# Graph stage of a GNN and mixture-of-experts kernel: four TensorE passes a tile in place of five, masks by ScalarE

## The chip, the cores and the metric

The kernel runs on one NeuronCore of a Trainium2 chip. TensorE (PE, with its weight loads as PEld), VectorE (DVE), ScalarE (ACT), GpSimd (POOL) and SyncE (SP) run side by side and wait for each other through semaphores; SP and POOL issue the DMAs. The metric is the device time of one execution in microseconds (us), lower is better. The kernel before takes 1105.47 us (median of three runs, 1104.73 to 1106.76).

## The reference, cut to what matters

The input `x` has 4096 rows of 256 and `adj` is 4096 x 4096, mostly zeros, with nonnegative entries. With c = layernorm(x):

```
mask = adj > 0
head = mask / max(sqrt(sum(mask * mask, axis=-1)), 1e-12)   # one scale s for each row
inc  = adj + head
x    = x + (inc @ c) / sum(inc, axis=-1)
x    = x + ffn(layernorm(x))      # router, top 2 of 8 experts, 256 -> 1024 -> 256, relu
```

Everything is float32 in the reference. The kernel keeps the precision by splitting each operand of a product into a high half and a low half (f16) and by adding the products that matter.

## The kernel before, in words

**The graph stage.** The rows of `adj` are worked off in 32 tiles of 128 rows, two tiles to a pair. For a tile, `adj` (transposed, so that its 4096 columns lie along partitions in 32 blocks) is the stationary operand, 128 x 128 at a time, and c is the moving operand, 256 columns and one column of constants (257), which gives the row sums. A tile comes in two halves ("units") of 16 blocks, 1 MB each, into four buffers. ACT makes the f16 high half of a unit (`make_high`, line 531), DVE the mask (`make_mask`, line 704) and the f16 low half (`make_low`, line 708). c lies in SBUF as `ch` and `cl` (high and low). PE does five matmuls for each block (lines 994 to 998), 160 for a tile:

- high x ch, high x cl and low x ch into one PSUM bank of the tile,
- mask x ch and mask x cl into another, unscaled.

After a tile, ACT copies both banks to `sums` (line 547). For a pair, DVE works out the scale s of each row by eleven small instructions (`rsqrt`, lines 672 to 677, called at 723), adds s times the mask's sums to the others (725), divides (729), adds x (733), normalizes (737 to 749), and the result is stored, transposed on PE (`turn`, 1007) and sent through the router (1018). DVE picks two experts for each row (`route`, lines 767 to 790) and the place in the expert's list (`list_places`, 795 to 804); `ranks` (1025 to 1029) on PE counts. POOL writes a row's places into a table in HBM by indirect DMAs (line 453), four for a pair. Meanwhile one eighth of an expert's weights is split into halves each tile (ACT line 540, DVE line 714); those of experts 4 to 7 go to HBM and come back when the graph's buffers are free.

**Order.** Each engine has its own program, written out by hand; the loops over pairs are loops of the machine (`Fori`). Ahead of them stand the loads of x, the layernorm of all x (ACT 518, DVE 686 to 697 and 830), `ch` (ACT 525) and `cl` (three quarters by POOL, line 445, one by DVE, line 850). SP loads a unit's buffer again once DVE has made the low half from it (line 301).

**The expert stage.** After the last pair the lists are finished, SP reads them back (line 393), POOL gathers rows by token (476), and PE multiplies 39 tiles of 256 rows by an expert's weights (1066 to 1068, 1095 to 1097). The change does not touch it, but for where the weights of experts 2 and 3 come from.

Of the kernel before, what the change touches and what calls it, by code (L numbers as in the profile page):

```python
# [20 lines left out]
P = 128  # L21
# [10 lines left out]
NPAIR = NT // 2  # L32
UJ = NT // 2
# [4 lines left out]
RSQRT_BITS = 0x5F3759DF  # L38
# [9 lines left out]
HE = E // 2  # L48
HM = 2 * HE
# [3 lines left out]
LAST = (TILES - 1) // 2  # L53

# [11 lines left out]
def moe_gnn_kernel(nc, x, adj_u, w_all, b1_t, b2_r, rw_t, out):  # L66


    with ExitStack() as ctx:
# [17 lines left out]
        lower = Wf[:, 0:HE * EW]  # L87
        upper = Wf[:, HE * EW:E * EW]

        xall = lower[:, 0:2 * NT * D].bitcast(F32).rearrange("p (t d) -> p t d", t=NT)
# [3 lines left out]
        for _ in range(6):  # L96
            parts.append(upper[:, at:at + UNIT])
            at += UNIT
        high, low, mask = parts[0:2], parts[2:4], parts[4:6]
        mask = [m.bitcast(BF16) for m in mask]  # L100

        pads = upper[:, at:at + 4 * PADQ].bitcast(I32).rearrange("p (q w) -> p q w", w=2)
# [8 lines left out]
        def region(n, dt):  # L111
# [21 lines left out]
        xt = sb("xt", [P, 2, D])  # L133
        x1t = sb("x1t", [P, 2, D])
# [3 lines left out]
        sums = sb("sums", [P, 2, 2, SX])  # L138
# [10 lines left out]
        var = sb("var", [P, NT])  # L149
        newton = sb("newton", [P, NT])  # L150
        hscale = sb("hscale", [P, 2])
        rec = sb("rec", [P, 2])
# [5 lines left out]
        z = sb("z", [P, 2, E])  # L158
        ez = sb("ez", [P, 2, E])
        prob = sb("prob", [P, 2, E])  # L160
        prob2 = sb("prob2", [P, 2, E])
        eq = sb("eq", [P, 2, E])
        oh = sb("oh", [P, 2, 2, E])
        sel = sb("sel", [P, 2, E], BF16)
        mx = sb("mx", [P, 2])
        m1 = sb("m1", [P, 2])
        m2 = sb("m2", [P, 2])
        km = sb("km", [P, 2])
        sm = sb("sm", [P, 2])
        gates = sb("gates", [P, K, 2])  # L170
        count = sb("count", [P, E])
        pos = sb("pos", [P, 2, E])
        place = sb("place", [P, 2, 2, E])
        slots = sb("slots", [P, 2, 2], I32)
        entry = sb("entry", [P, 2, 2, 2], I32)
# [8 lines left out]
            num[:, :, :].rearrange("p u d -> p (u d)"), sums[:, :, :, :].rearrange("p u s d -> p (u s d)")))  # L184
# [12 lines left out]
        acc = [PS[:, 2 * u:2 * u + 2, :] for u in range(2)]  # L197
        turned = PS[:, 4, :]
        logits = PS[:, 6, 0:2 * E].rearrange("p (u e) -> p u e", u=2)
        rank = PS[:, 7, 0:2 * E].rearrange("p (u e) -> p u e", u=2)  # L200
        total = PS[:, 7, 2 * E:3 * E]
# [25 lines left out]
        high_ready = sem("high_ready")  # L227
        mask_ready = sem("mask_ready")
        low_ready = sem("low_ready")
        unit_done = sem("unit_done")  # L230
        sums_ready = sem("sums_ready")
# [44 lines left out]
        def split_parts(i, v, upper_half):  # L276

            if upper_half:
                return stage_h[:, v, :], stage_l[:, v, :]
            return tuple(W_mats[:, bass.ds(i, 1), h, v * CH:(v + 1) * CH].rearrange("p a n -> p (a n)")  # L280
                         for h in range(2))

        def pairs(eng, body, *phases):

            body(0)
            body(1)
            for first, last in phases or [(2, NPAIR)]:
                with eng.Fori(first, last) as i:
                    body(i)

        def at_least(i, n):

            return not isinstance(i, int) or i >= n
# [5 lines left out]
        def _(sp):  # L299
            def load_unit(i, k):  # L300
                sp.dma_start(adj_sb[:, k, :],
                             adj_u[bass.ds(i, 1), k].rearrange("a p n -> p (a n)")).then_inc(adj_in[k], 16)

            def load_x(i):
                sp.dma_start(xt[:, :, :], x[bass.ds(i * 2 * P, 2 * P), :].rearrange("(u p) d -> p u d", u=2)
                             ).then_inc(x_in, 16)

            def load_w(c, v):

                sp.dma_start(stage[:, v, :], w_all[:, bass.ds(c * CH, CH)]).then_inc(wchunk_in[v], 16)  # L310

            def store_rows(i):
                rows = bass.ds(i * 2 * P, 2 * P)
                wait(sp, rows_low_ready, i + 1)
                sp.dma_start(xn_rows[rows, :].rearrange("(u p) d -> p u d", u=2),
                             xnt_hl[:, :, :]).then_inc(rows_out, 16)
                sp.dma_start(out[rows, :].rearrange("(u p) d -> p u d", u=2),
                             x1t[:, :, :]).then_inc(rows_out, 16)

            x_v = x.rearrange("(t p) d -> p t d", p=P)  # L320
            for g in range(LNG):
                sp.dma_start(xall[:, g * LNT:(g + 1) * LNT, :],
                             x_v[:, g * LNT:(g + 1) * LNT, :]).then_inc(x_all_in[g], 16)
                if g == 1:
                    load_unit(0, 0)
            for k in range(1, 4):
                load_unit(0, k)
# [4 lines left out]
            for v in range(2):  # L332
                load_w(v, v)
# [7 lines left out]
            def store_split(i, v):  # L341

                to = w_split.rearrange("p e (m h n) -> p (e m) h n", m=2, h=2)
                for h, part in enumerate((stage_h, stage_l)):
                    sp.dma_start(to[:, bass.ds(i - HM, 1), h, v * CH:(v + 1) * CH].rearrange("p a n -> p (a n)"),
                                 part[:, v, :]).then_inc(wsplit_out[v], 16)

            def load_expert(e):


                for v in range(2):
                    sp.wait_ge(wsplit_out[v], 32 * (2 * (e - HE) + 2))
# [6 lines left out]
            def body(i, more=True, upper_half=False):  # L359

                for k in range(4):
                    if more:
                        wait(sp, low_ready, 4 * i + k + 1)
                        load_unit(i + 1, k)
                    if k == 3 and at_least(i, 1):
                        store_rows(i - 1)
                        load_x(i)
                    if not more and k in (1, 3):
                        wait(sp, low_ready, 4 * i + k + 1)
                        load_expert(HE + k // 2)  # L370
                    if k in (1, 3):
                        v = k // 2
                        wait(sp, wlow_ready, 2 * i + v + 1)
                        if upper_half:
                            store_split(i, v)
                        if more:
                            load_w(2 * (i + 1) + v, v)

            body(0)
            body(1)  # L380
            with sp.Fori(2, HM) as i:
                body(i)
            with sp.Fori(HM, NPAIR - 1) as i:
                body(i, upper_half=True)
            sp.wait_ge(w_in, W_LOADED * HE)
            body(NPAIR - 1, more=False, upper_half=True)
# [12 lines left out]
            sp.wait_ge(table_put, 16 * (4 * NPAIR + 1))  # L399
# [6 lines left out]
            sp.wait_ge(unit_done, 2 * NT)  # L406
# [7 lines left out]
        def _(pool):  # L414
# [11 lines left out]
            pool.iota(entry[:, :, :, 0], [[0, 2], [P, 2]], base=-2 * P, channel_multiplier=1).then_inc(consts, 1)  # L426
# [15 lines left out]
            for g in range(LNG - 1):  # L442
                pool.wait_ge(ch_ready, g + 1)
                sl = slice(g * LNT, (g + 1) * LNT)
                pool.tensor_tensor(cl[:, sl, :], xall[:, sl, :], ch[:, sl, 0:D],
                                   ALU.subtract).then_inc(cl_ready, 1)

            def scatter(i):

                waits_apart(pool, (slots_ready, i + 1), (table_put, 16))  # L450
                for c in range(2):
                    for u in range(2):
# [4 lines left out]
            with pool.Fori(2, HM) as i:  # L457
                scatter(i - 2)

            pool.wait_ge(wlow_ready, 2 * HM)  # L460
            for e in range(HE):
                pool.memset(mark[:, e:e + 1], 0.0).then_inc(w_in, W_LOADED)
            with pool.Fori(HM, NPAIR) as i:
                scatter(i - 2)
            scatter(NPAIR - 2)
            scatter(NPAIR - 1)
# [46 lines left out]
        def _(act):  # L513
# [13 lines left out]
            def make_high(i, k):  # L527
                n = 4 * i + k
                wait(act, adj_in[k], 16 * (i + 1))
# [3 lines left out]
            def weight_high(i, v, upper_half):  # L533

                wait(act, wchunk_in[v], 16 * (i + 1))
                if not upper_half:
                    wait(act, cl_ready, LNG)
                elif not (isinstance(i, int) and i == HM):
                    wait(act, wsplit_out[v], 32 * (i - HM))
                act.activation(split_parts(i, v, upper_half)[0], stage[:, v, :], ACT.Copy,  # L540
                               scale=W_UP).then_inc(whigh_ready, 1)
# [21 lines left out]
            def body(i, upper_half=False):  # L563
                first = not at_least(i, 1)
                if first:
                    norm(0)
                    cur_high(0)
# [581 lines left out]
```

## Time and profile before

| what | value |
| --- | --- |
| median of the runs | 1105.47 us |
| profiled execution, its own time | 1106.35 us |
| its span, first to last instruction | 1104.6 us |
| PE busy | 1024.1 us, 93% of the span |
| PEld busy | 912.4 us, 83% |
| DVE busy | 731.6 us, 66% |
| ACT busy | 373.2 us, 34% |
| POOL busy | 320.0 us, 29% |
| DMA | 140.34 MB, mean 127 GB/s |

The span runs from the first instruction to the last; the execution's own time is 1.75 us longer. PE's busy time is a modelled one (matmuls overlap in the array), so the distance between the starts of two matmuls tells more than the length of one. In the 40 slices of the page PE stands at 9 tenths from slice 3 on, with one dip in slices 23 and 24, where the graph stage ends and the expert stage begins.

### The profile page before, as it was taken

How to read it: one execution, taken by the hardware profiler on the slowest of the kernel's cores; microseconds unless marked ns; L12 is line 12 of the kernel's file. 1: busy time of each engine (PE TensorE's matmuls, PEld its weight loads, DVE VectorE, ACT ScalarE, POOL GpSimd, SP SyncE). 2: the span in 40 equal slices, each digit the busy share in tenths (PEclk: the TensorE clock that was granted, in tenths of full speed). 3: DMA queues.
4: the chain of work that ended last, by engine and by line, in shares of the span. 5: the costliest groups of instructions: out<-in, count | busy, mean ns of one | idle time of the engine just before them, and what ended most of it. 6: DMA issues, size and time to landing. Idle time of an engine off the chain costs nothing.

```text
span 1104.6 us, 28380 instructions
## 1 busy us (share of the span) xinstructions
PE 1024.1 (93%) x9470; PEld 912.4 (83%) x9471; DVE 731.6 (66%) x1848; ACT 373.2 (34%) x550; POOL 320.0 (29%) x244
## 2 busy tenths in 40 slices
PE   0899999999999999999999629999999999999994
PEld 0688888888888888888888518989898989898983
DVE  7757887778778777887788535556565656565552
ACT  4433333333333323332333004434343434343430
POOL 2300012201221122102210232444445454545442
PEclk9899999999999999999999859999999999999997
DMA  9455357554865677546653622543233232323222
GB/s 347 152 187 185 122 137 216 165 156 123 213 158 197 144 234 218 188 142 222 219 200 113 141 27 32 121 124 52 43 52 49 46 52 43 52 43 52 43 43 29
DMA packets 60554, 140.34 MB, mean 127 GB/s; under 512 B 13552, under 2 KB 40432, under 8 KB 51184
## 3 DMA queue, kind: packets, MB, share of 16 engines
q1 hardware_dynamic: 43424, 119.15, 35.9%
q0 software_dynamic: 17104, 20.85, 11.5%
q8 instruction: 15, 0.25, 0.1%
q14 instruction: 11, 0.09, 0.0%
HBM read 112.06 MB, written 27.92 MB: 127 GB/s over the span
## 4 chain that ended last, share of the span: by engine, by line
PE 87%; issue 6%; DMA 3%; DVE 2%; POOL 1%; POOLq 0%; SPq 0%; ACT 0%; DVEq 0%; ACTq 0%
PE PS L994 10%; PE PS L997 10%; PE PS L996 9%; PE PS L995 9%; PE PS L998 9%; PE PS L1066 6%; PE PS L1067 6%; PE PS L1068 6%; PE PS L1095 6%; PE PS L1097 6%; PE PS L1096 6%; PE PS L1079 2%; DMA out<-stage,dest 1%; POOL table L453 1%; PE PS L1018 1%
## 5 line engine op out<-in xcount | busy, mean ns | idle before, releaser
L994 PE MATMUL PS<-R,W 128*128 128x257 f16 x1024 | 280.2, 274 | 4.4 <-DVE W L708 4.4
L996 PE MATMUL PS<-R,W 128*128 128x257 f16 x1024 | 280.3, 274 | 0.0
L997 PE MATMUL PS<-R,W 128*128 128x257 f16 x1024 | 280.3, 274 | 0.0
L995 PE MATMUL PS<-R,W 128*128 128x256 f16 x1024 | 279.8, 273 | 0.0
L998 PE MATMUL PS<-R,W 128*128 128x256 f16 x1024 | 279.7, 273 | 0.0
L453 POOL DMA_INDIRECT table<-entry,slots x64 | 93.5, 1461 | 507.5 <-issue 394.8
L611 ACT ACTIVATE R<-PS,b 128x256 f32<-128x256 f32 x312 | 131.0, 471 | 252.8 <-PE PS L1068 252.8
L488 POOL DMA_INDIRECT out<-stage,dest x78 | 131.8, 1689 | 206.3 <-DMA out<-stage,dest 115.5
L708 DVE SCALAR_TENSOR_TENSOR W<-W 128x2048 f16<-128x2048 f32 x64 | 146.6, 2291 | 47.6 <-ACT W L531 47.6
L531 ACT ACTIVATE W<-W 128x2048 f16<-128x2048 f32 x64 | 122.0, 1906 | 162.4 <-PE PS L998 162.4
L1066 PE MATMUL PS<-R,W 128*128 128x256 f16 x624 | 170.1, 273 | 3.0 <-issue 1.6
L1095 PE MATMUL PS<-W,R 128*128 x624 | 170.1, 273 | 0.0
L1067 PE MATMUL PS<-R,W 128*128 128x256 f16 x624 | 170.1, 273 | 0.0
L1068 PE MATMUL PS<-R,W 128*128 128x256 f16 x624 | 170.1, 273 | 0.0
L1096 PE MATMUL PS<-W,R 128*128 x624 | 170.1, 273 | 0.0
L1097 PE MATMUL PS<-W,R 128*128 x624 | 170.1, 273 | 0.0
L994 PEld LDWEIGHTS PS<-R,W 128*128 128x128 f16 x1024 | 101.6, 99 | 17.1 <-issue 4.9
L704 DVE TENSOR_SCALAR W<-W 128x2048 bf16<-128x2048 f32 x64 | 78.2, 1222 | 50.7 <-PE PS L998 50.6
L913 DVE TENSOR_TENSOR R<-R 128x512 f16<-128x512 f32 x156 | 108.1, 693 | 5.4
L998 PEld LDWEIGHTS PS<-R,W 128*128 128x128 bf16 x1024 | 100.5, 98 | 12.7
L996 PEld LDWEIGHTS PS<-R,W 128*128 128x128 f16 x1024 | 100.4, 98 | 12.8
L997 PEld LDWEIGHTS PS<-R,W 128*128 128x128 bf16 x1024 | 100.4, 98 | 11.9
(136 smaller groups left out, 1241.7 us busy)
## 6 DMA issues: line engine op xcount, KB each, us to landing
W<-adj_u SPq DMA_DIRECT2D x64, 1024.0 KB, 6.6
stage<-w_all SPq DMA_DIRECT2D x32, 512.0 KB, 6.8
W<-w_split SPq DMA_DIRECT2D x8, 1024.0 KB, 5.7
W<-x SPq DMA_DIRECT2D x4, 1024.0 KB, 10.7
xt<-x SPq DMA_DIRECT2D x16, 256.0 KB, 9.4
xn_rows<-xnt_hl SPq DMA_DIRECT2D x16, 256.0 KB, 6.2
out<-x1t SPq DMA_DIRECT2D x16, 256.0 KB, 8.3
w_split<-stage_h SPq DMA_DIRECT2D x16, 256.0 KB, 4.3
```

The lines of the kernel that those rows point to most:

```text
L708: dve.scalar_tensor_tensor(low[k % 2], adj_sb[:, k, :], ADJ_UP, high[k % 2], ALU.mult, ALU.subtract).then_inc(low_ready, 1)
L994: pe.matmul(a[:, 0:D + 1], high[h][:, s], ch[:, jt, 0:D + 1], start=on, stop=False)
L995: pe.matmul(a[:, 0:D], high[h][:, s], cl[:, jt, :], start=False, stop=False)
L996: pe.matmul(a[:, 0:D + 1], low[h][:, s], ch[:, jt, 0:D + 1], start=False, stop=off)
L997: pe.matmul(m[:, 0:D + 1], mask[h][:, s], ch[:, jt, 0:D + 1], start=on, stop=False)
L998: ins = pe.matmul(m[:, 0:D], mask[h][:, s], cl[:, jt, :], start=False, stop=off)
L1066: pe.matmul(o, w1h, x_high, start=(c == 0), stop=False)
L1067: pe.matmul(o, w1h, x_low, start=False, stop=False)
L1068: ins = pe.matmul(o, w1l, x_high, start=False, stop=(c == DC - 1))
L1095: pe.matmul(o, hh[b][:, fs], w2h, start=(f == 0), stop=False)
L1096: pe.matmul(o, hl[b][:, fs], w2h, start=False, stop=False)
L1097: ins = pe.matmul(o, hh[b][:, fs], w2l, start=False, stop=(f == FC - 1))
```

## The change

A tile's four passes are now mask x ch, high x ch, low x ch and u x cl, each of 32 matmuls. u = high + s * mask is made in the mask's place in SBUF, so the mask's product with cl is no longer made apart. s must be known for it: the count of a row comes out of the mask pass (its constant column). So the mask pass of tile t comes first, s is made while PE does other passes, and u x cl of tile t comes after the mask pass of tile t+1.

- **ACT** makes the mask by two instructions for a unit (Relu to bf16, Sign to f16), the high half as before, s by Ln and Exp, a diagonal matrix of s (`diag`), and the copy of the spread scales. It scales the mask's sums while it copies them from PSUM.
- **PE** spreads s along partitions by one matmul of ones with `diag`.
- **DVE** makes the low half as before, one Newton step on s, s * mask and the sum with high (two `tensor_tensor` of 2048 f16 elements for each unit, in place), and all of `cl`. The square roots of the layernorms start from ACT's Ln and Exp, too.
- The routing goes by four tiles ("quads") in place of pairs; POOL writes eight tables' columns for a quad. All units of the graph's buffers lie in the places of experts 2 to 7, so that six experts in place of four go through HBM. The programs of ACT, DVE and SP are unrolled.

```diff
@@ ScalarE
-            def make_high(i, k):
-                wait(act, unit_done, n - 1)
-                act.activation(high[k % 2], adj_sb[:, k, :], ACT.Copy, scale=ADJ_UP).then_inc(high_ready, 1)
...
-            def copy_sums(i, u):
-                act.activation(sums[:, u, :, 0:D + 1], acc[u][:, :, 0:D + 1], ACT.Copy).then_inc(sums_ready, 1)
+            def positive(t, h):
+                act.wait_ge(adj_in[n % 4], 16 * (n // 4 + 1))
+                wait(act, acc_done, t - 3)
+                act.activation(mu[t % 4][h].bitcast(BF16), adj_sb[:, n % 4, :], ACT.Relu).then_inc(positive_ready, 1)
+            def make_mask(t, h):
+                act.wait_ge(positive_ready, 2 * t + h + 1)
+                act.activation(mu[t % 4][h], mu[t % 4][h].bitcast(BF16), ACT.Sign).then_inc(mask_ready, 1)
+            def make_high(t, h):
+                wait(act, low_done, t - 1)
+                wait(act, u_ready, 2 * (t - 1))
+                act.activation(high[t % 2][h], adj_sb[:, n % 4, :], ACT.Copy, scale=ADJ_UP).then_inc(high_ready, 1)
+            def count_root(t):
+                act.wait_ge(cnt_ready, t + 1)
+                act.activation(cnt_root[:, b], cnt[:, b], ACT.Ln, scale=1 / (CUR_UP * ADJ_UP ** 2)
+                act.activation(cnt_root[:, b], cnt_root[:, b], ACT.Exp, scale=-0.5).then_inc(cnt_root_ready, 1)
+                wait(act, spread_ready, t)
+                act.activation(diag[:, :], ident16[:, :], ACT.Identity, scale=cnt_root[:, b]).then_inc(diag_ready, 1)
+            def copy_spread(t):
+                act.wait_ge(spread_ready, t + 1)
+                wait(act, scaled_ready, 2 * t)
+                act.activation(scale_row[:, :], spread, ACT.Copy).then_inc(scale_row_ready, 1)
+            def scale_mask_sums(t):
+                act.wait_ge(hscale_ready, t + 1)
+                wait(act, num_ready, t - 1)
+                act.activation(mask_sums[:, b, 0:D + 1], macc[b][:, 0:D + 1], ACT.Identity,
+                               scale=hscale[:, b:b + 1]).then_inc(mask_sums_ready, 1)
@@ VectorE
-            def make_mask(i, k):
-                wait(dve, unit_done, n - 1)
-                dve.tensor_scalar(mask[k % 2], adj_sb[:, k, :], 0.0, None, ALU.is_gt).then_inc(mask_ready, 1)
...
+            def counts(t):
+                dve.wait_ge(mask_done, t + 1)
+                dve.tensor_scalar(cnt[:, b:b + 1], macc[b][:, D:D + 1], CUR_UP, None, ALU.max).then_inc(cnt_ready, 1)
+            def head_scale(t):
+                dve.wait_ge(cnt_root_ready, t + 1)
+                newton_step(hscale[:, b], cnt[:, b], cnt_newton[:, b], cnt_root[:, b],
+                            1 / (CUR_UP * ADJ_UP ** 2)).then_inc(hscale_ready, 1)
+            def add_mask(t, h):
+                dve.wait_ge(scale_row_ready, t + 1)
+                dve.tensor_tensor(m, m, scale_row[:, :].unsqueeze(1).to_broadcast([P, UJ, P]), ALU.mult
+                                  ).then_inc(scaled_ready, 1)
+            def add_high(t, h):
+                dve.wait_ge(scaled_ready, 2 * t + h + 1)
+                dve.tensor_tensor(mu[t % 4][h], mu[t % 4][h], high[t % 2][h], ALU.add).then_inc(u_ready, 1)
+            def residual(t):
+                dve.wait_ge(acc_done, t + 1)
+                dve.wait_ge(mask_sums_ready, t + 1)
+                dve.tensor_tensor(num[:, b, 0:D + 1], acc[b][:, 0:D + 1], mask_sums[:, b, 0:D + 1],
+                                  ALU.add).then_inc(num_ready, 1)
...
             def list_places(q):
-                wait(dve, table_put, 64 * pair + 16)
+                dve.wait_ge(table_put, 128 * q + 16)
@@ TensorE
-                    pe.matmul(a[:, 0:D + 1], high[h][:, s], ch[:, jt, 0:D + 1], start=on, stop=False)
-                    pe.matmul(a[:, 0:D], high[h][:, s], cl[:, jt, :], start=False, stop=False)
-                    pe.matmul(a[:, 0:D + 1], low[h][:, s], ch[:, jt, 0:D + 1], start=False, stop=off)
-                    pe.matmul(m[:, 0:D + 1], mask[h][:, s], ch[:, jt, 0:D + 1], start=on, stop=False)
-                    ins = pe.matmul(m[:, 0:D], mask[h][:, s], cl[:, jt, :], start=False, stop=off)
+            def u_pass(q, r):
+                    wait(pe, u_ready, 2 * t + h + 1)
+                        ins = pe.matmul(o, mu[r][h][:, jj * P:(jj + 1) * P], cl[:, jt, :],
+                                        start=False, stop=(jt == NT - 1))
+            def spread_scales(q, r):
+                wait(pe, diag_ready, t + 1)
+                wait(pe, scale_row_ready, t)
+                pe.matmul(spread, ones[:, :], diag[:, :], start=True, stop=True).then_inc(spread_ready, 1)
+            def period(q, r):
+                mask_pass(q, r, 0)
+                mask_pass(q, r, 1)
+                u_pass(*((q - 1, 3) if r == 0 else (q, r - 1)))
+                high_pass(q, r, 0)
+                spread_scales(q, r)
+                high_pass(q, r, 1)
+                low_pass(q, r, 0)
+                low_pass(q, r, 1)
```

How the instructions now stand on three engines. On PE before, the five matmuls of a block follow each other; this is one block of the first tile (994 to 998 are the lines, W holds the stationary operand, R is c).

```order
L994 MATMUL PS<-R,W 128x257
L995 MATMUL PS<-R,W 128x256
L996 MATMUL PS<-R,W 128x257
L997 MATMUL PS<-R,W 128x257
L998 MATMUL PS<-R,W 128x256
```

Now PE goes through a whole tile pass by pass; these are the rows of tile 2: mask (L1041), u of the tile before (L1071), high in two halves (L1053) with the spread of the scales between them (L1079), low (L1060).

```order
L1041 MATMUL PS<-R,W 128x257 x32
L1071 MATMUL PS<-R,W 128x256 x32
L1053 MATMUL PS<-R,W 128x257 x16
L1079 MATMUL PS<-diag,ones 128x128
L1053 MATMUL PS<-R,W 128x257 x16
L1060 MATMUL PS<-R,W 128x257 x32
```

A block's fifth matmul is gone, and the pass that needs DVE's product stands one mask pass behind the tile that it belongs to.

On ACT before, this is the whole of pair 1, so two tiles: four high halves (L531), sums (L547), rows (L552), the transposed rows (L557) and weights (L540).

```order
L531 ACTIVATE W<-W 128x2048
L547 ACTIVATE sums<-PS 128x2x257
L531 ACTIVATE W<-W 128x2048
L540 ACTIVATE W<-stage 128x1024
L531 ACTIVATE W<-W 128x2048
L552 ACTIVATE xnt_hl<-xnt 128x2x256
L547 ACTIVATE sums<-PS 128x2x257
L531 ACTIVATE W<-W 128x2048
L557 ACTIVATE xnT<-PS 128x512
L540 ACTIVATE W<-stage 128x1024
```

Now this is one tile (tile 1): two high halves (L547), Relu (L536) and Sign (L540) of the next tile's two units, between them the root of the count (L553, L556), `diag` (L559), the copy of the spread (L565) and the mask's sums (L572), and the weights (L582).

```order
L547 ACTIVATE W<-W 128x2048 x2
L536 ACTIVATE W<-W 128x2048
L553 ACTIVATE cnt_root<-cnt 128x1
L556 ACTIVATE cnt_root<-cnt_root 128x1
L559 ACTIVATE diag<-ident,cnt_root 128x128
L540 ACTIVATE W<-W 128x2048
L565 ACTIVATE scale_row<-PS 128x128
L536 ACTIVATE W<-W 128x2048
L572 ACTIVATE mask_sums<-PS,hscale 128x257
L540 ACTIVATE W<-W 128x2048
L582 ACTIVATE W<-stage 128x1024
```

ACT had two instructions of 2048 elements for a tile and has six, and the small ones wait for DVE and PE in the midst of them.

On DVE before, a unit has a mask (L704) and a low half (L708); these rows are the start of a pair, up to the first steps of the scale (L721 and behind).

```order
L704 TENSOR_SCALAR W<-W 128x2048
L708 SCALAR_TENSOR_TENSOR W<-W 128x2048
L704 TENSOR_SCALAR W<-W 128x2048
L708 SCALAR_TENSOR_TENSOR W<-W 128x2048
L721 TENSOR_SCALAR var<-sums 128x2
L672 TENSOR_SCALAR hscale<-var 128x2
L673 TENSOR_SCALAR hscale<-hscale 128x2
```

Now this is tile 3, from its second low half (L740) to the weights (L771): the rows of the pair before (L809), the scale (L711 to L713), the tile before (L779 to L786), s * mask (L760) and the sum with high (L766).

```order
L740 SCALAR_TENSOR_TENSOR W<-W 128x2048
L809 SCALAR_TENSOR_TENSOR xnt_hl<-xnt,xnt_hl 128x2x256
L711 SCALAR_TENSOR_TENSOR cnt_newton<-cnt_root 128x1
L712 TENSOR_TENSOR cnt_newton<-cnt_newton,cnt 128x1
L713 SCALAR_TENSOR_TENSOR hscale<-cnt_newton,cnt_root 128x1
L779 TENSOR_TENSOR num<-PS,mask_sums 128x257
L782 RECIPROCAL rec<-num 128x1
L784 SCALAR_TENSOR_TENSOR x1t<-num,rec,x1t 128x256
L786 BN_STATS st2<-x1t 128x6
L760 TENSOR_TENSOR W<-W,scale_row 128x2048 x2
L766 TENSOR_TENSOR W<-W 128x2048 x2
L771 SCALAR_TENSOR_TENSOR W<-stage,W 128x1024
```

DVE has lost its two masks of a tile and gained four products or sums of the same length.

## Rows read from the trace of the kernel before

**Rows 1.** Windows, one pair: us, PE, PEld, DVE, ACT, POOL busy, PEclk, DMA, GB/s.

```profile
283.97:320.43 36.46, 36.46 (x339) 32.68 (x340) 28.26 (x74) 11.77 (x12) 6.27 (x5) 1.00 0.66 164
```

**Rows 2.** Waits, whole span: who waited, for whom, us, times, longest.

```profile
ACT W L531 <- PE PS L998: 162.4, 30, 5.5
```

**Rows 3.** Timeline of PE (start, length, line): steady matmuls, and one after a gap.

```profile
283.92 0.27 PE L994 MATMUL PS<-R,W 128*128 128x257 f16 x1
...
289.40 0.27 PE L994 MATMUL PS<-R,W 128*128 128x257 f16 x1
...
668.66 0.28 PE L1066 MATMUL PS<-R,W 128*128 128x256 f16 x1 [1.64 <-issue]
```

**Rows 4.** Timeline of DVE in the same pair: start, length, line, operands.

```profile
295.32 2.29 DVE L708 SCALAR_TENSOR_TENSOR W<-W 128x2048 f16<-128x2048 f32 x1 [1.13 <-ACT W L531]
297.53 0.16 DVE L721 TENSOR_SCALAR var<-sums 128x2 f32<-128x2 f32 x1
...
299.90 0.89 DVE L725 SCALAR_TENSOR_TENSOR num<-sums,hscale 128x257 f32<-128x257 f32 x2
300.82 0.17 DVE L729 RECIPROCAL rec<-num 128x2 f32<-128x2 f32 x1
301.20 0.88 DVE L733 SCALAR_TENSOR_TENSOR x1t<-num,rec,xt 128x256 f32<-128x256 f32 x2 [0.21 <-DVE rec L729]
302.11 0.75 DVE L737 BATCH_NORM_STATS2 st<-x1t 128x6 f32<-128x256 f32 x2
302.78 1.21 DVE L704 TENSOR_SCALAR W<-W 128x2048 bf16<-128x2048 f32 x1
303.91 2.29 DVE L708 SCALAR_TENSOR_TENSOR W<-W 128x2048 f16<-128x2048 f32 x1
...
315.20 0.69 DVE L755 SCALAR_TENSOR_TENSOR xnt_hl<-xnt,xnt_hl 128x512 f16<-128x512 f32 x1
315.80 1.22 DVE L714 SCALAR_TENSOR_TENSOR W<-stage,W 128x1024 f32 x1
```

**Rows 5.** The DVE instruction of line 708, all 64: ns, min, median, max.

```profile
L708 DVE SCALAR_TENSOR_TENSOR W<-W x64: 2282/2292/2294, 33.9 to 604.7; 128x2048 f16<-128x2048 f32 x64
```

**Rows 6.** Timeline of ACT in the same pair.

```profile
293.39 1.90 ACT L531 ACTIVATE W<-W 128x2048 f16<-128x2048 f32 x1
295.19 1.05 ACT L540 ACTIVATE W<-stage 128x1024 f32 x1
```

**Rows 7.** Groups of ACT by shape: total us, mean ns of one.

```profile
L611 ACT ACTIVATE R<-PS,b 128x256 f32<-128x256 f32 x312 | 131.0, 471 | 252.8 <-PE PS L1068 252.8
...
L620 ACT ACTIVATE R<-PS 128x1024 f16<-128x1024 f16 x39 | 39.9, 1024 | 24.2 <-PE PS L1079 24.2
...
L561 ACT ACTIVATE ez<-z 128x16 f32<-128x16 f32 x16 | 3.5, 216 | 46.1 <-DVE z L777 46.1
```

**Rows 8.** SP's issues at the start; DMAs of the first 60 us: KB, us to landing.

```profile
1.92 1.98 SPq L301 DMA_DIRECT2D W<-adj_u  x1
...
W<-adj_u SPq DMA_DIRECT2D x7, 1024.0 KB, 10.8
```

**Rows 9.** Timeline of ACT at the start: layernorm of eight blocks of x.

```profile
17.05 4.04 ACT L518 ACTIVATE W<-W,shift,rstd 128x256 f32<-128x256 f32 x8 [14.97 <-DVE shift L697]
```

**Rows 10.** Timeline from the graph stage to the expert stage, five engines.

```profile
620.78 0.27 PE L998 MATMUL PS<-R,W 128*128 128x256 f16 x1
...
627.70 0.19 DVE L804 TENSOR_REDUCE slots<-place 128x4 int32<-128x32 f32 x1
...
631.99 1.41 POOL L453 DMA_INDIRECT table<-entry,slots  x1 [0.30 <-issue]
...
641.63 0.17 DVE L801 COPY entry<-gates 128x4 f32<-128x4 f32 x1 [1.90 <-DMA table<-entry,slots]
...
652.70 0.38 SPq L393 DMA_DIRECT2D listed<-table  x1
...
661.16 0.28 PE L1066 MATMUL PS<-R,W 128*128 128x256 f16 x1 [1.39 <-ACT R L620]
```

More of the change, by code:

```diff
@@ L32 @@
 NPAIR = NT // 2
+NQ = NT // 4
 UJ = NT // 2
@@ L274, in waits_apart, with split_parts @@
                 wait(eng, s, v)
-        def split_parts(i, v, upper_half):
-            if upper_half:
+        def split_parts(c):
+            v, half = c % 2, c // 2 % 2
+            if c >= HE * NCH:
                 return stage_h[:, v, :], stage_l[:, v, :]
[L280 to L293, printed above, removed]
+            return tuple(W_mats[:, 2 * (c // NCH) + half, h, v * CH:(v + 1) * CH] for h in range(2))
         block = ctx.enter_context(nc.Block())
@@ L739, in norm_rows, with make_low @@
-            def norm_rows(i, pair, per):
-                after(i, per, apart=True)
+            def make_low(t, h):
+                n = 2 * t + h
+                dve.wait_ge(high_ready, n + 1)
+                wait(dve, low_done, t - 1)
+                if t < 2:
+                    dve.wait_ge(table_put, 16)
+                dve.scalar_tensor_tensor(low[t % 2][h], adj_sb[:, n % 4, :], ADJ_UP, high[t % 2][h], ALU.mult,
+                                         ALU.subtract).then_inc(low_ready, 1)
@@ L773, in route @@
[L773 to L782 removed]
+                return a.unsqueeze(2).to_broadcast([P, 4, E])
@@ L1031, in body, with ranks @@
-            def body(i):
-                unit(i, 0)
-                if at_least(i, 2):
-                    ranks(i - 2)
-                unit(i, 1)
-                if at_least(i, 1):
-                    turn(i - 1)
-                unit(i, 2)
-                if at_least(i, 1):
-                    router(i - 1)
-                unit(i, 3)
-            pairs(pe, body)
-            ranks(NPAIR - 2)
+            def ranks(quad):
+                wait(pe, sel_ready, quad + 1)
+                sel_f = sel[:, :, :].rearrange("p u e -> p (u e)")
+                pe.matmul(rank, tri[:, :], sel_f, start=True, stop=False)
+                for d in range(1, 4):
+                    pe.matmul(rank[:, d * E:4 * E], ones[:, :], sel_f[:, 0:(4 - d) * E], start=False, stop=(d == 3))
+                for u in range(4):
+                    ins = pe.matmul(total, ones[:, :], sel[:, u, :], start=(u == 0), stop=(u == 3))
+                ins.then_inc(rank_ready, 1)
@@ L1045, in _, with body @@
+            def body(q):
+                for r in range(4):
+                    period(q, r)
+            body(0)
+            body(1)
+            with pe.Fori(2, NQ) as q:
+                body(q)
+            u_pass(NQ - 1, 3)
+            ranks(NQ - 2)
             turn(NPAIR - 1)
-            router(NPAIR - 1)
-            ranks(NPAIR - 1)
+            router(NPAIR - 1, 1, NQ - 1)
+            ranks(NQ - 1)
             def part(e, which, f0, n):
```

669 lines of the change are left out of this document (360 added, 309 removed).

## The prediction

> **What bounds the kernel now.** First the windows by stage. In a pair of the steady graph stage [rows 1] PE is busy for all of the 36.46 us at the full granted clock (1.00, the 2.4 GHz level), DVE for 28.26 and ACT for 11.77: a tile costs 18.23 us, and PE sets it. Next the waits [rows 2]: the longest of ACT is for PE (162.4 us in all), not the other way round. So a pass less on PE is worth its time, until the next engine is full. DVE, with 14.1 us a tile, is near that already. The timeline gives PE's step: from 283.92 to 289.40 [rows 3] lie 50 matmuls, 0.1096 us each; 320 of them are 35.07 us of the pair, so transposes, router and ranks take 1.39 us a pair.
>
> The end of the run is PE again: the expert stage, from the first expert matmul at 661.16 [rows 10] to the end of the span (1104.6), 443.4 us. Nothing of it changes. Between the stages lies a chain through DVE, POOL and DMAs: 620.78 + 0.27 to 661.16 [rows 10], 40.1 us.
>
> **The change, engine by engine, for one tile.** Steps are from start to start, since neighbours overlap a little.
>
> PE: 128 matmuls instead of 160, 128 x 0.1096 = 14.03 us; half of the 1.39 us; one short matmul for the spread, 0.11 at most. Together 14.8 us, 3.4 less than before.
>
> ACT: six instructions of 2048 elements for two. One takes 1.80 us (293.39 to 295.19 [rows 6]). Two of them read or write only 2-byte numbers in a form that the trace lacks; line 620, f16 to f16, takes 1024 ns for 1024 elements and line 540, from float32, 1.05 us [rows 6, 7], so I take the same 1.80: 10.8 us. Weights 1.05. The mask's sums 0.47, as line 611 [rows 7]. Ln and Exp at 0.22 each, as line 561 [rows 7], `diag` between 0.22 and 0.47, say 0.35, and 0.15 for the waits between them: 0.95. The copy of the spread 0.3. For a pair two small ones more and two copies of 512 elements, between 0.47 and 1.05, say 0.6: 1.65, half of it for a tile, 0.8. Sum 14.4 us: just under PE.
>
> DVE: it loses two masks (step 1.13, 302.78 to 303.91 [rows 4]) and most of the 24 small instructions of the two roots. What it has now:
> - two low halves at 2.21 (295.32 to 297.53): 4.42
> - weights, line 714 at 315.80: 1.2
> - one count and three Newton instructions at 0.20 (twelve in 297.53 to 299.90): 0.8
> - residual of one tile: half of 0.92, then 0.38, half of 0.91, half of 0.67 (299.90 to 302.78): 1.6
> - per pair six small ones, two of 0.46, and 0.60 for the low half of the rows (315.20 to 315.80): 2.7, so 1.35 a tile
> - per quad 27 small ones of the routing: 5.4, so 1.35 a tile
> - four products or sums of 2048 f16 elements (s * mask, + high): unknown.
>
> All of these steps are from rows 4. Without the unknown it is 10.7 us, and I add 0.35 for instructions that wait twice (0.21 shows ahead of line 733 [rows 4]): 11.05.
>
> **The unknown.** The trace has no DVE instruction with two tensors of 2-byte numbers. From above it is bounded by line 708 (float32 and f16, step 2.21, one element at a time), from below by line 704 (one tensor, step 1.13 [rows 4]). Four of them cost 4.5 or 8.8 us, the tile 15.55 or 19.9. I take 1.13, since the bytes favour it: line 704 reads 2048 x 4 bytes in its 1.21 us; the new ones at that speed would read 2048 x (2 + 2), the same rate on the same path, while line 708 in its 2.29 us reads 6 bytes for each element.
>
> What the Trainium skill says of it: by "VectorE: DVE Perf Modes" (the perf-mode tier table), a `tensor_tensor` whose operands are all 16-bit in SBUF handles two elements a cycle, 1224 ns for 2048, and float32 one, 2293 ns; line 708 agrees with the second figure, and no run here shows the first. By "Vector Engine (DVE) Microarchitecture Reference" (section 5.1) a row that is read again and again, as the spread scales are, keeps that mode. By it the tile would be 15.5 us as in my sum; by the nearest row with two tensors it would be 19.9.
>
> **A tile, then, is set by DVE: 15.55 us**, with PE waiting 0.7 of it. Such waits do not cost the clock: after 1.64 us without a matmul the next took 0.28 us [rows 3], the full level. Do the engines' mutual waits make a longer loop? Two loops go through all of them. Spread (PE), copy (ACT, 0.3), four products (4.5), u pass (3.5), first high half (1.75), next spread: 10 us. Mask's sums (ACT), Sign 1.8, weights 1.05, high 1.8, then on DVE low 2.2, count, low 2.2, up to ten small ones 2.0, Newton 0.6, next sums: about 12. Both are shorter than 15.55, so the queues of single engines decide. SP loads a unit's buffer after its low half, about two tiles ahead of use, against 10.8 us to landing even in the crowded start [rows 8]: hidden.
>
> **Start.** Landing of the first unit: issued at 1.92 before, at the same place in its queue now, and 10.8 to landing [rows 8]: 13 us. ACT then makes Relu, Sign and high of it, 5.5; root and Newton, 1.6; its half of the layernorm, 4.04 [rows 9]; two parts of `ch`, 3.7: 28. The same again for the second unit and half, 14.9: 43. DVE meanwhile ends its layernorm and the low half at 40 and makes all four parts of `cl` (line 708's 2.21 each, in place of POOL): 49. Count, root and `diag` 1.2; Sign 1.8; copy 0.3; Relu 1.8; sums 0.5; Sign 1.8; then PE's half mask pass 1.75 and u pass 3.5: the u pass of tile 0 ends at 62 us.
>
> **Rest of the graph stage:** 31 more tiles x 15.55 = 482, so the last matmul at 544, where it now stands at 621.
>
> **Between the stages.** The last residual, the list of quad 6 and its slots: 3.9 us after the last matmul (before 6.7, 621.05 to 627.70 [rows 10]; the long root is gone). POOL then writes eight scatters at 1.26 (before four): the last starts at 12.7. It lands 9.6 later, as that of 631.99 did, for which DVE waited until 641.63 [rows 10]: 22.3. The next list ends at 23, eight scatters again, the last starts at 31.7; landing and issue of the list take about 6.4 (a scatter of 646.25 before, 652.70 [rows 10]): 38; from there to the first expert matmul 8.5 (652.70 to 661.16): 46.5, 6.4 more than before.
>
> **Sum:** 544 + 46.5 + 443.4 = 1034 of span. The profiled execution is 1.75 us longer than its span (1106.35 to 1104.6) and 0.9 above the median, so 1035 us. The six experts through HBM cost nothing: the first of them is wanted only after the tiles of two experts, some 100 us into the stage.
>
> **The rivals.**
> 1. *All four products at one element a cycle.* Place: `add_mask` and `add_high` on DVE. Price: 4 x 1.08 = 4.3 us on every tile, which is then 19.9: 1035 + 31 x 4.3 = 1168 us, slower than before. It decides from a tile of 15.55 + 70 / 31 = 17.8 us upward. For it: every two-tensor row of the trace runs so [rows 4, 5]. Against it: each of those has a float32 operand.
> 2. *Only the product with the spread row is slow*, since its second operand is read over and over. 2 x 1.08 more, 17.7 a tile, 1102 us: no gain.
> 3. *Mutual waits after all.* With three engines at 14.4 to 15.55 there is little slack, the routing loads some tiles with 2 us more than others, and an ACT instruction that waits for DVE holds the Sign of the next mask behind it. 16.3 to 17.3 us a tile, 1058 to 1089. For it: the queues are in strict order. Against it: the two loops above have 3 to 5 us to spare.
> 4. *POOL's scatters hold DVE up.* One lasts up to 1.41 us (631.99 [rows 10]), about 1 as a rule, eight come in four tiles, so each tile could lose 2 us: 1097 us. Line 708 has two inputs in SBUF, and beside the 64 scatters it stayed between 2282 and 2294 ns in all of its 64 [rows 5]; that speaks against it. The Trainium skill, "SBUF — State Buffer" (who interferes with whom), says that a DVE instruction with two SBUF inputs and a GpSimd one that reads SBUF shut each other out, whichever starts first; on DVE's side the trace does not agree.
> 5. *DVE is not the limit* and PE's 14.8 are reached: 1035 - 31 x 0.75 = 1012.
>
> **How the numbers follow.** Forecast 0.68, with a range of its own of 1012 to 1057 (rival 5, 0.03, at its edge). Rival 1 0.08, rival 2 0.09, rival 3 0.10, rival 4 0.02. The range reaches to 1096 and so takes in rival 3; what is left out is rival 1, most of rival 2, and a little below. No change to be told (within 0.2%, 2 us) is only rival 2's neighbourhood: 0.03. Slower: rival 1 and a third of rival 2, 0.11. Faster 0.86.
>
> **What would show it.** In a steady window of four tiles: 62 us, DVE busy over 90% of it, ACT nearly so, PE waiting for `u` or the scale by less than 1 us a tile at the full clock; lines 760 and 766 at 1.2 us. If they stand at 2.3, rival 1 or 2; if they stand at 1.2 and no engine is full, rival 3. The last u pass near 544 and the first expert matmul 46 us behind it test the two ends. A PEclk under 1.00 in the stage would make the prediction wrong in a way that I give no price.

## The result, and the profile after

| | before | after |
| --- | --- | --- |
| median | 1105.63 us (four runs, 1104.73 to 1106.76) | 1027.97 us (four runs, 1024.96 to 1031.96) |
| profiled execution, its span | 1106.35, 1104.6 us | 1024.96, 1023.2 us |
| last graph matmul ends | 621.05 us | 533.0 us |
| from there to the first expert matmul | 40.1 us | 46.4 us |
| expert stage | 443.4 us | 443.8 us |

The ratio is 0.9299, with a 95% interval of 0.9281 to 0.9317. The forecast was 1035 us, with a range of 1012 to 1096. The two profiled executions differ by 81.4 us: the graph stage is 88.0 shorter, the way to the expert stage 6.3 longer, the expert stage 0.4 longer.

The page of the kernel after, busy time of each engine:

```profile
PE 921.2 (90%) x8462; PEld 814.1 (80%) x8463; DVE 739.4 (72%) x1507; ACT 625.5 (61%) x834; POOL 304.0 (30%) x239
```

The window of four steady tiles answers to the pair of [rows 1]; the columns are the same.

```profile
281.08:342.53 61.45, 59.67 (x551) 53.02 (x549) 57.17 (x106) 55.16 (x58) 12.41 (x8) 1.00 0.73 230
```

A tile takes 61.45 / 4 = 15.36 us, where it took 18.23. Three engines are nearly full: PE 97%, DVE 93%, ACT 90%. The clock is at its full level.

The groups by shape hold the new products (lines 760, 766), the low half (740) and ACT's three kinds of 2048 elements. They answer to [rows 4 to 6].

```profile
L740 DVE SCALAR_TENSOR_TENSOR W<-W 128x2048 f16<-128x2048 f32 x64 | 146.0, 2285 | 5.8 <-ACT W L547 5.7
L540 ACT ACTIVATE W<-W 128x2048 f16<-128x2048 bf16 x64 | 121.8, 1904 | 0.1
L536 ACT ACTIVATE W<-W 128x2048 bf16<-128x2048 f32 x64 | 121.7, 1902 | 11.1 <-DMA W<-adj_u 11.1
L760 DVE TENSOR_TENSOR W<-W,scale_row 128x2048 f16<-128x2048 f16 x64 | 75.3, 1218 | 4.6 <-ACT scale_row L565 4.6
L766 DVE TENSOR_TENSOR W<-W 128x2048 f16<-128x2048 f16 x64 | 75.3, 1218 | 0.0
L565 ACT ACTIVATE scale_row<-PS 128x128 f16<-128x128 f32 x32 | 8.8, 276 | 46.0 <-PE PS L1079 45.9
```

All 128 products take 1.22 us, so rivals 1 and 2 are gone. The last row answers to [rows 2]: ACT still waits for PE in the sum. DVE's waits are small, and in the steady tiles no u pass waits for a product.

So who sets the tile? The chain of waits through one odd tile (start, length, what) is all PE, but for one detour:

```profile
302.45 3.49 PE PS L1071 x32
305.94 0.44 PE PS L1087 x4
306.38 1.76 PE PS L1053 x16
308.14 0.07 PE PS L1079
308.21 0.02 issue
308.23 0.02 ACT scale_row L565
...
308.41 0.02 ACT W L536
308.43 1.78 issue
310.21 0.60 ACT xnT L598
310.80 0.04 issue
310.85 1.06 PE PS L1099 x8
311.91 3.54 PE PS L1060 x32
```

In every odd tile PE transposes a pair's rows (line 1087) and sends them through the router (1099) after the high pass. The router waits for ACT's copy of the transposed rows (598). That copy was possible at 306.4, but it stands in ACT's queue behind the copy of the spread (565), which waits for PE's spread at 308.2, and behind a Relu (536) of 1.8 us. PE's second high half ends near 309.8; the router starts at 310.85. PE loses about 1.05 us for each pair. The tiles alternate: from the mask pass at 298.77 to the next at 315.28 are 16.51 us with the router, the one ahead, from 284.45, took 14.32.

### The profile page after: what moved, and what is told of

It is laid out like the page before. It is cut to its first block, busy times and chain, and to the rows that moved or that the text cites. A ratio compares the mean times of both kernels' runs of the same rounds, so it can differ in the third digit from the quotient of the medians.

```text
span 1023.2 us, 25128 instructions
## 1 busy us (share of the span) xinstructions
PE 921.2 (90%) x8462; PEld 814.1 (80%) x8463; DVE 739.4 (72%) x1507; ACT 625.5 (61%) x834; POOL 304.0 (30%) x239
## 4 chain that ended last, share of the span: by engine, by line
PE 82%; DMA 5%; DVE 4%; issue 4%; ACT 4%; POOL 1%; SPq 0%; POOLq 0%; ACTq 0%; DVEq 0%
PE PS L1041 10%; PE PS L1060 10%; PE PS L1071 10%; PE PS L1053 8%; PE PS L1177 7%; PE PS L1179 7%; PE PS L1178 7%; PE PS L1206 7%; PE PS L1208 6%; PE PS L1207 6%; DMA W<-w_split 2%; PE PS L1190 2%; PE PS L1099 1%; DMA W<-adj_u 1%; DMA out<-stage,dest 1%
## 5 line engine op out<-in xcount | busy, mean ns | idle before, releaser
L456 POOL DMA_INDIRECT table<-entry,slots x64 | 89.9, 1404 | 311.4 <-DVE slots L862 294.3
L1177 PE MATMUL PS<-R,W 128*128 128x256 f16 x624 | 170.1, 273 | 3.0 <-issue 1.6
L1178 PE MATMUL PS<-R,W 128*128 128x256 f16 x624 | 170.1, 273 | 0.0
L1179 PE MATMUL PS<-R,W 128*128 128x256 f16 x624 | 170.1, 273 | 0.0
L740 DVE SCALAR_TENSOR_TENSOR W<-W 128x2048 f16<-128x2048 f32 x64 | 146.0, 2285 | 5.8 <-ACT W L547 5.7
L1041 PE MATMUL PS<-R,W 128*128 128x257 f16 x1024 | 121.7, 278 | 8.2 <-ACT R L523 5.8
L536 ACT ACTIVATE W<-W 128x2048 bf16<-128x2048 f32 x64 | 121.7, 1902 | 11.1 <-DMA W<-adj_u 11.1
L540 ACT ACTIVATE W<-W 128x2048 f16<-128x2048 bf16 x64 | 121.8, 1904 | 0.1
L1053 PE MATMUL PS<-R,W 128*128 128x257 f16 x1024 | 121.0, 275 | 0.0
L1041 PEld LDWEIGHTS PS<-R,W 128*128 128x128 f16 x1024 | 101.6, 99 | 23.5 <-ACT R L523 6.1
L547 ACT ACTIVATE W<-W 128x2048 f16<-128x2048 f32 x64 | 118.6, 1904 | 0.0
L1060 PE MATMUL PS<-R,W 128*128 128x257 f16 x1024 | 118.0, 273 | 0.0
L1071 PE MATMUL PS<-R,W 128*128 128x256 f16 x1024 | 117.0, 273 | 0.1
L991 DVE SCALAR_TENSOR_TENSOR stage<-PS,b 128x512 f32<-128x512 f32 x38 | 26.3, 691 | 116.1 <-PE PS L1208 116.1
L1060 PEld LDWEIGHTS PS<-R,W 128*128 128x128 f16 x1024 | 100.3, 99 | 12.2
L1053 PEld LDWEIGHTS PS<-R,W 128*128 128x128 f16 x1024 | 99.6, 98 | 12.6
```

The source lines that it names most:

```text
L740: dve.scalar_tensor_tensor(low[t % 2][h], adj_sb[:, n % 4, :], ADJ_UP, high[t % 2][h], ALU.mult, ALU.subtract).then_inc(low_ready, 1)
L1041: ins = pe.matmul(o, mu[r][h][:, jj * P:(jj + 1) * P], ch[:, jt, 0:D + 1], start=(jt == 0), stop=(jt == NT - 1))
L1053: pe.matmul(o, high[r % 2][h][:, jj * P:(jj + 1) * P], ch[:, jt, 0:D + 1], start=(jt == 0), stop=False)
L1060: ins = pe.matmul(o, low[r % 2][h][:, jj * P:(jj + 1) * P], ch[:, h * UJ + jj, 0:D + 1], start=False, stop=False)
L1071: ins = pe.matmul(o, mu[r][h][:, jj * P:(jj + 1) * P], cl[:, jt, :], start=False, stop=(jt == NT - 1))
L1177: pe.matmul(o, w1h, x_high, start=(c == 0), stop=False)
```

## The experiments

Theory P: PE sets the tile, by its own 14.8 us and this wait. Theory D: DVE sets it, as predicted. The kernel before ran beside each group of experiments; ratios are against it (after: 0.9299).

### E1: the transposed rows copied ahead of the copy of the spread

```diff
                     make_mask(t + 1, 0)
+                if t % 2 and t >= 3:
+                    copy_turned((t - 3) // 2)
                 copy_spread(t)
                 if t + 1 < NT:
                     positive(t + 1, 1)
-                if t % 2 and t >= 3:
-                    copy_turned((t - 3) // 2)
```

> ACT copies the transposed rows (line 598) ahead of the copy of the spread, where it waits for PE anyway, in place of behind the Relu. Theory P (PE sets a tile: 14.83 us of its own in the mean, and in every odd tile about 1.05 us of waiting for that copy, ahead of the router): the wait goes, 30.72 us a pair become 29.7, 16 us less over the stage: 1012 us, at most 1018 if DVE's 14.7 us a tile come into the way. Theory D (DVE sets a tile, as predicted, and PE's wait only fills what PE has to spare): the copy's place does not matter, 1026 to 1030.

Measured: 1013.59 us (1009.13 to 1017.58), ratio 0.9143 [0.9115, 0.9171]. PE's timeline in an odd tile has no gap ahead of the router, and four tiles take 59.13 us, PE busy for all of them:

```profile
299.70 0.22 PE L1079 MATMUL PS<-diag,ones 128*128 128x128 f16 x1
299.76 1.92 PE L1053 MATMUL PS<-R,W 128*128 128x257 f16 x16
301.52 0.96 PE L1099 MATMUL PS<-rw,xnT 128*128 128x8 f32 x8
...
276.18:335.31 59.13, 59.13 (x551) 53.02 (x548) 56.90 (x106) 55.09 (x58) 12.41 (x8) 1.00 0.77 239
```

A tile is 14.78 us. The graph stage ends at 516.7 instead of 533.0, 16.4 earlier. Theory P expected 16, theory D nothing.

### E2: the sum with high cut short

```diff
-                dve.tensor_tensor(mu[t % 4][h], mu[t % 4][h], high[t % 2][h], ALU.add).then_inc(u_ready, 1)
+                few = slice(0, 8)
+                dve.tensor_tensor(mu[t % 4][h][:, few], mu[t % 4][h][:, few], high[t % 2][h][:, few], ALU.add
+                                  ).then_inc(u_ready, 1)
```

> The sum with high (line 766) is done for 8 of 2048 columns only, so the product of most of high with c's low half is left out; every step keeps its place in the order. DVE has 2.1 us less to do in each tile. Theory P: DVE is not what the tile waits for, 1025 to 1030. Theory D: the tile falls by as much as PE allows, from 15.36 to 14.83 us, so to about 1012.

Measured: 1030.42 us (1021.72 to 1031.2), ratio 0.9286 [0.9239, 0.9333]. Four tiles as above:

```profile
253.62:315.06 61.44, 59.66 (x551) 53.01 (x548) 49.41 (x105) 55.04 (x58) 10.10 (x8) 1.00 0.74 230
```

DVE's busy time falls from 57.17 to 49.41 us, and the four tiles stay at 61.44. DVE doesn't set them.

### E3: E1 and E2 together

> Both edits together: the transposed rows copied first, and the sum with high done for 8 of 2048 columns only (most of high times c's low half is left out). Theory P: PE's 14.83 us a tile and nothing else, 1012; what the first edit alone stays above it is DVE's share. Theory D: 1012 as well, but all of it is owed to the shorter sums, so that the first edit adds nothing to the second.

Measured: 1007.85 us (1006.92 to 1009.96), ratio 0.9111 [0.9089, 0.9133]. The window again:

```profile
274.73:333.86 59.13, 59.13 (x550) 53.03 (x548) 49.23 (x106) 54.96 (x58) 10.10 (x8) 1.00 0.78 240
```

It is E1's 59.13 us. So in E1, too, DVE takes no part, and the gain is the order's alone. The 5.7 us between the medians of E1 and E3 are not in the tiles. The spans of the two profiled executions differ by 10.6 us (1015.8 and 1005.2), and 6.3 of these are the expert stage, 450.9 and 444.6 us (the last section returns to it).

### E9: the router later, ACT as it was

```diff
-                if r == 1 and not first:
-                    router(2 * q - 1, 1, q - 1)
-                if r == 3:
-                    router(2 * q, 0, q)
                 low_pass(q, r, 0)
+                if r == 1 and not first:
+                    router(2 * q - 1, 1, q - 1)
+                if r == 3:
+                    router(2 * q, 0, q)
                 low_pass(q, r, 1)
```

> ACT's program stays as it is; PE goes through the router one half pass (16 matmuls, 1.75 us) later, between the two halves of the low pass. Theory P: the copied transposed rows, late by about 1.05 us ahead of the router, are there by then, so the wait goes as it went when ACT copied them first, 16 us less: 1010 to 1016. If that gain came from something else in ACT's order (the mask's sums or the Relu in another place), this order gives nothing: 1026 to 1030.

Measured: 1009.47 us (1007.14 to 1017.27), ratio 0.9144 [0.9093, 0.9196], four tiles 59.13 us. The same gain from the other end of the wait, with no change in ACT's program: the wait itself was the cost.

### E4: five passes in the new kernel

```diff
-                    ins = pe.matmul(o, mu[r][h][:, jj * P:(jj + 1) * P], ch[:, jt, 0:D + 1],
-                                    start=(jt == 0), stop=(jt == NT - 1))
+                    part = mu[r][h][:, jj * P:(jj + 1) * P]
+                    pe.matmul(o, part, ch[:, jt, 0:D + 1], start=(jt == 0), stop=False)
+                    ins = pe.matmul(o[:, 0:D], part, cl[:, jt, :], start=False, stop=(jt == NT - 1))
...
-                u_pass(*((q - 1, 3) if r == 0 else (q, r - 1)))
...
-                for h in range(2):
-                    add_mask(t, h)
-                for h in range(2):
-                    add_high(t, h)
```

(High gets its second matmul in the same way; the spread, its copy and `diag` are left out, and the first tile waits for `cl`.)

> The fold alone is undone: mask times c's low half is again a pass of its own, u, the spread scales and their products are gone; masks by ScalarE, quads, unrolled programs and the weights through HBM stay. PE has 160 x 0.1096 + 0.75 = 18.3 us a tile. Theory P or D (the time came from the pass): tile 0 ends near 64, 31 tiles of 18.3 are 567, with 46.5 and 443.8 behind it 1122 us, a little above the kernel before. Rival theory S (the rest of the rewrite, above all the masks off DVE and the unrolled programs, gave a good part of the 77 us): 1080 or less.

Measured: 1122.49 us (1120.68 to 1125.5), ratio 1.0149 [1.0123, 1.0176]. Four tiles of the five passes:

```profile
251.27:324.03 72.76, 72.76 (x673) 65.21 (x672) 39.58 (x89) 53.44 (x49) 9.40 (x8) 1.00 0.64 196
```

A tile is 18.19 us, as before the change. The rest of the rewrite by itself costs 1.5%. Of the 14.3 us between the spans of E4 and of the kernel before, 6.4 lie in the graph stage, whose first pass waits for `cl` from DVE and starts at 44.34 instead of 36.46; 6.1 lie on the way to the expert stage and 1.8 in that stage. Theory S falls: the fold is worth some 94 us between the medians of E4 and of the kernel after.

### E5 and E6: the price of a slow product

```diff
-        scale_row = sb("scale_row", [P, P], F16)
+        scale_row = sb("scale_row", [P, P])
```

> The copied spread scales stand in SBUF as float32 in place of f16, nothing else changes; so the product of line 760 has an operand of four bytes. That makes it the second rival of the prediction: 2.29 us a product for 1.22, 2.16 us more for DVE in each tile. Theory P (DVE fills 58.9 of the 61.45 us of four tiles, 14.7 a tile, and so had 0.6 to spare): DVE now sets the tile at 16.9 to 17.3 us, 1028 + 31 x 1.5 to 1.9 = 1075 to 1087. Theory D (DVE sets the tile already): all 2.16 us are paid, 1095 to 1102. If the product keeps its 1.22 us: 1028.

E5 measured: 1070.9 us (1065.62 to 1076.47), ratio 0.9694 [0.9655, 0.9733]. Line 760 now takes 2282 ns. DVE waits for no other engine from 100 to 500 us. These rows are the middle of one of its tiles, from the count to the residual, and the count four tiles on (columns as in [rows 4]):

```profile
323.64 0.14 DVE L747 TENSOR_SCALAR cnt<-PS 128x1 f32<-128x1 f32 x1
323.71 2.27 DVE L740 SCALAR_TENSOR_TENSOR W<-W 128x2048 f16<-128x2048 f32 x1
325.90 0.68 DVE L809 SCALAR_TENSOR_TENSOR xnt_hl<-xnt,xnt_hl 128x512 f16<-128x512 f32 x1
326.51 0.15 DVE L711 SCALAR_TENSOR_TENSOR cnt_newton<-cnt_root 128x1 f32<-128x1 f32 x1
...
326.96 0.43 DVE L779 TENSOR_TENSOR num<-PS,mask_sums 128x257 f32<-128x257 f32 x1
...
390.50 0.14 DVE L747 TENSOR_SCALAR cnt<-PS 128x1 f32<-128x1 f32 x1
```

From count to count these four tiles take 66.86 us, 16.72 each:

```profile
323.64:390.50 66.86, 60.69 (x540) 52.68 (x538) 65.10 (x106) 55.67 (x57) 14.41 (x9) 0.97 0.67 212
```

So here DVE sets the tile, and with both products at 1.22 us (2 x 1.064 less) it would need 14.6 us, by this estimate. Of the 2.13 us added, 16.72 - 15.36 = 1.36 are paid (between the medians, 43 / 31 = 1.4): the rest was DVE's slack. The expected 1075 to 1087 was a little high, since DVE's work was taken at 14.7.

> The float32 spread scales together with the transposed rows copied ahead of the copy of the spread. Where DVE sets the tile at 16.9 us or more, PE's wait for the transposed rows is hidden, and the order that is worth 14 us alone is worth nothing here: within 4 us of the run with the float32 scales alone. If PE's waits add to DVE's work, 10 to 16 us less than that run.

E6 measured: 1066.13 us (1065.4 to 1070.57), ratio 0.9645 [0.9612, 0.9678], 4.8 us less than E5 (at most 4 had been expected) with intervals that overlap, where the same order was worth 14.4 alone. The tiles are E5's:

```profile
323.25:390.10 66.85, 61.91 (x550) 53.62 (x548) 65.09 (x106) 55.55 (x57) 14.42 (x9) 0.97 0.67 212
```

The longest waits of PE from 100 to 500 us (total, times, longest) show what happened, E5 first:

```profile
PE PS L1099 <- ACT xnT L598: 23.3, 12, 2.3
```

```profile
PE PS L1071 <- DVE W L766: 21.3, 16, 2.0
```

PE waits about as long, only at another place: ahead of the u pass in place of the router. A wait is worth removing only at the engine that sets the time.

### E7 and E8: the list of quad 6 earlier

```diff
@@ PE
                     router(2 * q, 0, q)
+                if isinstance(q, int) and q == NQ - 1 and r == 3:
+                    ranks(NQ - 2)
...
-            ranks(NQ - 2)
@@ DVE
+            list_places(NQ - 2)
             residual(NT - 1)
             variances(NPAIR - 1)
-            list_places(NQ - 2)
```

(PE's loop ends one quad earlier, and the last quad is written out behind it.)

> PE counts the ranks of quad 6 in the last tile, behind its high half, in place of behind the last u pass, and DVE makes that quad's list at the end of the tile's work, ahead of the last residual; the last quad of PE's loop is written out for it. POOL's eight scatters of quad 6 then land before DVE wants to change their source for quad 7. Theory: the wait of 7.3 us at line 859 goes, and nothing else is late: 46.5 us between the stages become about 39, 1020.5 us. Rival: another chain (the normed rows of the last pair to HBM, the scatters of quad 7) ends only a little earlier, so 1 to 3 us are gained: 1025 to 1027.

These rows are from the way between the stages in the kernel after (they answer to [rows 10]): DVE's two lists and POOL's last scatter of quad 6 between them.

```profile
536.01 0.22 DVE L862 TENSOR_REDUCE slots<-place 128x8 int32<-128x64 f32 x1
...
545.34 0.96 POOL L456 DMA_INDIRECT table<-entry,slots  x1 [0.30 <-issue]
...
553.79 0.17 DVE L859 COPY entry<-gates 128x8 f32<-128x8 f32 x1 [7.33 <-DMA table<-entry,slots]
554.07 0.22 DVE L862 TENSOR_REDUCE slots<-place 128x8 int32<-128x64 f32 x1
```

And in E7:

```profile
532.42 0.22 DVE L862 TENSOR_REDUCE slots<-place 128x8 int32<-128x64 f32 x1
...
549.74 0.17 DVE L859 COPY entry<-gates 128x8 f32<-128x8 f32 x1 [4.32 <-DMA table<-entry,slots]
```

Measured: 1024.24 us (1022.03 to 1028.22), ratio 0.9262 [0.9227, 0.9296]. Only 3 to 4 of the 7.3 us: the list moved no further than 3.6 us, because DVE's products and weights of the last tile stand ahead of it, and a wait of 4.32 us is left. The gain lies within the runs' own spread. The trace speaks for it: the first expert matmul starts at 575.60 instead of 579.39. In that execution the expert stage is 2.8 us longer, so the spans differ by only 1.0.

> Both orders together: the transposed rows copied first, and the list of quad 6 made before the last u pass. They lie in different stages, so the gains add: 1013.6 - 7 = 1006 us, range 1002 to 1011.

E8 measured: 1005.72 us (1005.03 to 1007.73), ratio 0.9094 [0.907, 0.9119]. It is the fastest version that was run, 22 us under the kernel after. That it meets the expected 1006 is partly luck: the list was put at 7 us there, and E7 gave 3.7. In E8's trace the way between the stages takes 42.6 us for 46.4, 3.8 less; with the 16.4 us of E1 that is 20.2, and the rest lies within the runs' spread.

## Why the prediction was right, and where it was not

- **The fold pays by PE's pass.** Right: 18.23 to 15.36 us a tile. E4 gives it back by undoing the fold.
- **PE's 14.8 us.** Right: 14.78 in E1, E3 and E9, where PE waits for nothing.
- **The product at 1.13 a step.** Right: line 760 takes 1.22 us, and so do all four. E5 shows the other end with one operand of four bytes, 2.28 us. The Trainium skill, "VectorE: DVE Perf Modes" (the perf-mode tier table), gives a `tensor_tensor` of 2048 elements 1224 ns in bf16 and 2293 ns in float32, and this case's traces agree: 1218 in f16, and 2282 with one of the two operands in float32.
- **Rival 1 and 2's price.** E5 is rival 2 made real. It was put at 17.7 us a tile and 1102; it came to 16.7 and 1071, and is still faster than before. The base was too high: DVE had slack that was taken for work.
- **DVE sets the tile at 15.55 us.** Wrong, though the number is 0.2 off. DVE's own work is 14.6 us, by the estimate from E5. The 0.35 that was added for instructions that wait twice shows in no row of E5's tile, and some small groups were put too dear: count and Newton are 0.5 (rows of E5) for 0.8, and a pair's small ones 2.3 (rows of the kernel after) for 2.7. With 14.6, DVE would have been the second engine and PE's 14.8 the forecast, 1012, as in rival 5.
- **"Do the engines' mutual waits make a longer loop? Two loops go through all of them."** This is the step that failed. There is a third: spread (PE), copy of the spread (ACT), Relu, copy of the transposed rows, router (PE). It isn't long. It decides because PE wants the copied rows 1.6 us after the spread (308.2 to 309.8), while ACT, which waits for the spread with the copy behind it in its queue, needs 2.6 us from there (308.23 to 310.80). E1 takes 1.16 us from each pair, near 0.6 from a tile. That is rival 3 in kind, waits through ACT's strict queue, at another place than the Sign that it named and below the 0.75 to 1.75 us that it was given. By chance 14.8 + 0.6 comes near 15.55. E1, E2, E3 and E9 tell the two apart; the time alone does not.
- **"Such waits do not cost the clock."** Right for the kernel after: PE waits 0.89 us (by the profile's rows) ahead of the router, and the granted clock of the four tiles is 1.00. It does not hold for every longer wait. From 200 to 380 us of E5, PE waited four times for 2.25 us or a little more ahead of the router, and the clock fell after three of them. These are two of the four, at 262.11 after 2.25 us and at 328.99 after 2.26 us, each window from the router to the next mask pass:

```profile
262.11:268.21 6.10, 6.10 (x41) 4.88 (x41) 6.10 (x5) 6.10 (x5) 0.00 (x0) 0.72 1.00 297
328.99:333.42 4.43, 4.43 (x41) 4.04 (x42) 4.43 (x3) 4.43 (x4) 0.00 (x0) 1.00 1.06 349
```

  The first ran in part at the 1.2 GHz level and took 1.67 us more for the same matmuls. DVE set the tile there, so no cost of it shows: four tiles take 66.86 us in E5 and 66.85 in E6. What tells the two waits apart stays open.
- **Rival 4, POOL's scatters.** Gone. Line 740 of the kernel after, beside 64 scatters (min, median and max), and the scatters of the kernel before:

```profile
L740 DVE SCALAR_TENSOR_TENSOR W<-W x64: 2272/2283/2294, 22.9 to 519.3; 128x2048 f16<-128x2048 f32 x64
L456 POOL DMA_INDIRECT table<-entry,slots x64: 954/959/3032, 169.0 to 563.5; - x64
L453 POOL DMA_INDIRECT table<-entry,slots x64: 952/960/2707, 136.9 to 646.3; - x64
```

  DVE isn't stretched, POOL is, up to three times, and was so before: the 1.41 us of the prediction was not the longest. What stretches it was not tested. By the Trainium skill, "SBUF — State Buffer" (who interferes with whom), either could hold up the other; on DVE's side the trace doesn't show it.
- **The two ends.** The first u pass ends at 62.6 (62 predicted). Between the stages it is 46.4 us for 46.5, with the wait at line 859 on the way, and the expert stage took 443.8 for 443.4. The graph stage ended at 533.0, not 544. From the first u pass to the last (starts, 59.09 and 529.36) lie 470.3 us: 28 tiles of 15.36, the first two, which have no router, of 14.1, and the last step of 12.1 with no mask pass of a next tile in it. Here 31 x 15.55 = 482 had been put. These 11 us are all of the difference between the span of 1034 that was forecast and the 1023.2 of the profile.

## What to carry to other kernels

When a change fills three engines to 90% and more, look for the loop in the queues and not for the fullest engine: follow the chain through every kind of tile (here the odd ones with the router) and ask of each wait of the setting engine what stands ahead of the awaited instruction in the other queue. An instruction whose input is ready belongs ahead of one that must wait, not behind it; here two lines moved in ACT's program were worth 14 us between the medians. And test the engine that you believe sets the time by taking work from it: if nothing moves, it is another.

## What was not expected of the hardware

The expert stage, the same in all of these kernels, took 443.8 us in the profile of after and 450.9 in that of E1 (450.6 in E2). In E1 PE waits within that stage for gathered rows (total, times, longest, in us), which it does not in the profile of after:

```profile
PE PS L1190 <- DMA R<-xn_rows,tok: 3.1, 2, 2.6
```

And it starts at the lower level of TensorE's clock. These are the window of the first 3.3 us of the expert stage, after and then E1 (columns as in [rows 1]):

```profile
579.39:582.69 3.30, 3.30 (x31) 2.94 (x32) 0.77 (x2) 1.22 (x4) 1.24 (x2) 1.00 0.31 81
```

```profile
564.89:568.19 3.30, 3.30 (x17) 2.38 (x18) 0.00 (x0) 0.55 (x2) 1.25 (x2) 0.53 0.32 81
```

At a granted clock of 0.53 (the 1.2 GHz level) 17 matmuls start where 31 do at 1.00. Ahead of it, E1's PE had stood still 0.54 us for rows to transpose, in after it had not. This is part of why runs of one kernel lie up to 10 us apart here (E1 1009.13 to 1017.58, E9 1007.14 to 1017.27), and why windows of the graph stage stand beside the medians. What makes the rows late in one execution and not in another stays open; the loads of the experts through HBM, which run at that time, were not varied.
